# Four streams of small attention blocks on one core: all engine orders, PSUM banks and probability buffers dealt out anew, loads and stores by a table, 74 fillings for 323

**Trace summary.** How to read it: one execution, slowest core, us unless ns; L and a number is a source line. 1 busy time by engine, 2 the same in 40 slices (tenths; PEclk the granted TensorE clock), 3 DMA queues, 4 the chain that set the end, 5 groups by cost and what they waited for, 6 DMA issues and landing times.

```text
span 1055.4 us, 38728 instructions
## 1 busy us (share of the span) xinstructions
PE 997.7 (95%) x16957; PEld 721.3 (68%) x16957; DVE 793.3 (75%) x2232; ACT 635.5 (60%) x938; POOL 320.3 (30%) x389
## 2 busy tenths in 40 slices
...
DMA packets 13720, 13.59 MB, mean 13 GB/s; under 512 B 617, under 2 KB 13170, under 8 KB 13298
## 3 DMA queue, kind: packets, MB, share of 16 engines
...
## 4 chain that ended last, share of the span: by engine, by line
PE 37%; DVE 9%; ACT 5%; POOL 2%; issue 2%; POOLq 0%; ACTq 0%; DVEq 0%
PE pair L711 7%; PE pair L919 6%; PE pair L914 4%; PE pair L698 4%; PE pair L785 3%; PE pair L818 2%; PE pair L938 2%; DVE mx L1373 2%; ACT PT L1014 2%; PE pair L686 2%; ACT KQ L980 2%; PE pair L952 2%; PE pair L705 1%; PE pair L795 1%; PE pair L967 1%
## 5 line engine op out<-in xcount | busy, mean ns | idle before, releaser
L1014 ACT ACTIVATE PT<-pair 128x1024 f32<-128x1024 f32 x184 | 180.4, 1030 | 118.8 <-PE pair L919 109.4
L1373 DVE TENSOR_REDUCE mx<-pair 128x16 f32<-128x1024 f32 x184 | 218.6, 1216 | 43.1 <-PE pair L919 42.6
L919 PEld LDWEIGHTS pair<-KQ 32*128 32x128 f32 (+3 forms) x4416 | 170.5, 157 | 36.3 <-issue 3.0
L919 PE MATMUL pair<-KQ 32*128 32x128 f32 (+3 forms) x4416 | 180.1, 253 | 1.7 <-ACT PT L1014 0.6
L711 PE MATMUL pair<-xf,W_all 128*128 128x512 f32 x336 | 177.5, 624 | 2.1 <-ACT xf L980 1.2
L1400 POOL TENSOR_SCALAR ve<-mv 128x4 f32<-128x4 f32 x64 | 16.8, 263 | 486.5 <-DVE mv L1093 472.4
L980 ACT ACTIVATE KQ<-pair,c 128x512 f32<-128x512 f32 x160 | 100.5, 692 | 42.4 <-PE pair L711 41.8
L686 PE MATMUL pair<-warm 128*128 128x512 bf16 (+3 forms) x581 | 111.7, 387 | 12.8 <-DVE Y L1177 4.3
L938 PE MATMUL pair<-PT,V 128*32 128x64 f32 x5120 | 94.0, 221 | 2.2 <-ACT PT L1014 0.7
L980 ACT ACTIVATE V<-pair 64x512 f32<-64x512 f32 x128 | 79.2, 619 | 24.3 <-PE pair L818 22.6
L938 PEld LDWEIGHTS pair<-PT,V 128*32 128x32 f32 x5120 | 78.3, 110 | 22.1 <-issue 9.0
...
## 6 DMA issues: line engine op xcount, KB each, us to landing
...
```

Source lines behind the costliest of these rows:

```text
L919: last[u] = pe.matmul(banked[u // 2][:, at:at + 2 * S], stationary[rows_, seq].rearrange("p r t -> p (r t)"), moving[rows_, seq].rearrange ...
L1014: act.activation(PT[:, place, :], banks.of("B", a, s, v)[:], ACT.Exp, scale=float((D // (2 * PAIRS[a])) ** -0.5)).then_inc(*banks.drain((" ...
L1373: dve.tensor_reduce(dst, banks.of("A", a, s, v)[:].rearrange("p (u m t) -> p u m t", u=2, t=S), AX.X, ALU.max).then_inc(*banks.drain(("A", ...
```

**Timings so far.**

| what | value |
|---|---|
| measured time, median of 3 runs | 1057.02 us (1055.11 to 1057.31) |
| profiled execution's own time; its span | 1057.35 us; 1055.4 us |
| PE busy | 997.7 us (95%) |
| PE busy with fillings (L686), part of it | 111.7 us, 581 matmuls |
| DVE busy | 793.3 us (75%) |
| ACT busy | 635.5 us (60%) |
| POOL busy | 320.3 us (30%) |
| granted TensorE clock, mean | 0.994 |

**Reference program.**

```python
# L0: attention 0 (16 heads, causal, on x), attention 1 (16 heads, on ctx), MLP 128-128-128 with ReLU
x1 = layernorm(x + mha(x, x, Wq1, Wk1, Wv1, mask0, causal=True), ln1_g, ln1_b)
x2 = layernorm(x1 + mha(x1, context, Wq2, Wk2, Wv2, mask1, causal=False), ln2_g, ln2_b)
x  = layernorm(x2 + mlp(x2) * mask0, ln3_g, ln3_b)
# L1: attention 2 (16 heads, layernorm(x) on layernorm(ctx)), MLP 128-512-128 with SiLU
x  = x + attend(layernorm(x) @ Wq.T, layernorm(ctx) @ Wkv.T) @ Wo.T + bo
x  = x + silu(x @ W1.T + b1) @ W2.T + b2
# L2: attention 3 (16 heads, causal), attention 4 (16 heads, on ctx), MLP 128-512-128 with ReLU
x  = x + mha(ln1(x), ln1(x), ln1(x), causal=True);  x = x + mha(ln2(x), ctx, ctx, causal=False)
x  = x + relu(ln3(x) @ ffn_w1 + ffn_b1) @ ffn_w2 + ffn_b2
# L3: attentions 5, 6, 7 (4 heads; 5 on ctx, 6 and 7 on themselves), each with
enc = layer_norm(softmax(relu(q@Wq+bq) @ relu(k@Wk+bk).T / sqrt(32)) @ relu(v@Wv+bv) + q)
enc = leaky_relu(enc @ Wff + bff, 0.2) + enc
```

**Patch.** The five lists are replaced: PE, ACT, DVE and POOL get other orders of the same steps, other banks and other probability buffers, and SP gets a list of its own for the loads of the second group and all stores, where it had loops (the waits ahead of each transfer stay as they were). PE's list held 244 steps with fillings, 323 fillings in all; the new one holds 29 steps with 74. `values` keeps its output bank by stream and half, not by stream alone, so that two halves may be open at once. The arithmetic of every step is the same. Of the lists, the beginning, a stretch of the middle, and the new one of SP are shown.

```diff
 ORDER = {
     "PE": """
-        0.0.0 x@7+1; 0.0.1 x@6; 0.0.0 pq@7 pk@6; 0.0.3 x@5; 0.0.1 pq@4+1; 0.0.2 x@7; 0.0.1 pk@3 pv@2+1; 0.0.0 pv@6
-        first@7; 0.0.2 pq@3; 0.0.0 length@7; 0.0.3 pq@6+1; 0.0.0 maskrow@7+2; 0.0.3 pk@2; 0.0.0 A0@02; 0.0.1
...
-        0.2.2 kv@5; 0.1.3 v3; 0.2.0 A1@02; 0.1.3 t1@7+1; 0.2.2 pk@3+2 pv@6+1 x1@2; 0.2.0 maxrow@7+2; 0.2.2 fc1@6;
-        0.2.0 B0@01+1 B1@23+1 v0@1 v1; 0.2.1 q@0; 0.2.2 fc2@5; 0.2.0 t0@4 v2@1 v3; 0.2.3 kv@5; 0.2.1 pq@0; 0.2.3
-        pk@5+1; 0.2.1 A0@13+1; 0.2.0 t1@1+1; 0.2.3 pv@0; 0.3.0 o@1+3; 0.2.1 A1@12; 0.2.3 x1@0+1; 0.3.0 wo@1+1; 0.2.3
...
+        0.0.0 x@0; 0.0.1 x@1+8; 0.0.0 pq@0 pk@1 pv@2; 0.0.1 pq@0; 0.0.0 first@1+2; 0.0.2 x@2; 0.0.0 length@3; 0.0.1
+        pv@0; 0.0.0 maskrow@1; 0.0.2 pq@2; 0.0.3 x@3; 0.0.0 A0@02; 0.0.3 pv@3 pq@2; 0.0.0 A1@23; 0.0.3 pk@3; 0.0.1
...
+        maxrow@3; 0.5.0 ksum@7; 0.0.2 v2@0; 0.1.1 pv@1; 0.0.2 v3; 0.1.0 B0@23; 0.0.2 t1@0; 0.1.1 pk@1; 0.1.0 B1@13
...
+        maxrow@2; 0.2.3 pv@3; 0.1.3 t1@1; 0.2.0 B0@23; 0.5.0 maskrow@2; 0.5.2 maskrow@3; 0.2.0 B1@32 v0@0 v1; 0.2.1
+        q@1; 0.5.3 maskrow@4; 0.2.0 t0@0; 0.2.1 pq@1; 0.2.0 v2@5 v3; 0.2.1 A0@03; 0.2.0 t1@5; 0.2.3 x1@2; 0.3.0 o@3+3;
+        0.2.3 fc1@2; 0.3.0 wo@3; 0.2.3 fc2@2; 0.2.1 A1@03; 0.3.0 x@3 up0@3 up1@5; 0.2.2 q@0; 0.3.0 up2@1 up3@3; 0.2.2
...
+    "SP": """
+        1.0.0 xin; 1.0.1 xin; 1.0.3 xin; 1.0.2 xin; 1.0.0 cin; 1.0.1 cin; 1.0.2 cin; 1.0.3 cin; 0.8.0 out; 0.8.1 out;
+        0.8.2 out; 0.8.3 out; 1.8.0 out; 1.8.2 out; 1.8.1 out; 1.8.3 out
...
-                for section.group in range(1, GROUPS):
-                    for s in range(STREAMS):
+                def step(name, a, s):
+                    if name == "xin":
                         sp.wait_ge(*vec.at("sum", 1, s, ago=1))
                         sp.dma_start(Xin[s][:], x_g[section.group, s]).then_inc(*x_in[s].mark(by=16))
-                    for s in range(STREAMS):
+                    elif name == "cin":
                         sp.wait_ge(*banks.ready("pk", 5, s, ago=1))
                         sp.wait_ge(*banks.ready("pv", 5, s, ago=1))
                         sp.dma_start(C[s][:], c_g[section.group, s]).then_inc(*c_in[s].mark(by=16))
-                for section.group in range(GROUPS):
-                    for s in range(STREAMS):
+                    elif name == "out":
                         sp.wait_ge(*(vec if section.group == GROUPS - 1 else pool).at("enc", 8, s))
                         sp.dma_start(o_g[section.group, s], X[s][:]).then_inc(*x_out[s].mark(by=16))
...
                     if v % 2 == 0:
-                        outputs[s] = room("OT", a, s, v // 2)
+                        outputs[s, v // 2] = room("OT", a, s, v // 2)
```

More of the change, by code:

```diff
@@ L58 @@
[L58 to L67, removed]
@@ new lines @@
+        x1@3; 0.2.0 pk@4; 0.1.0 t0@2; 0.1.2 pq@3; 0.5.3 ksum@1; 0.1.1 A0@32; 0.1.3 pv@0; 0.5.0 pv@1; 0.1.1 A1@12;
+        0.1.0 v2@0 v3; 0.1.2 kv@1; 0.2.0 pv@0; 0.1.2 pk@1 pv@2; 0.1.0 t1@0; 0.5.2 ksum@3; 0.1.3 pk@4; 0.1.1 maxrow@1;
+        0.1.2 first@3; 0.1.1 B0@23; 0.2.3 kv@0; 0.1.3 first@1; 0.1.2 length@0; 0.1.1 B1@13; 0.1.2 maskrow@0; 0.1.1
+        v0@1 v1; 0.2.0 x1@0; 0.1.2 A0@23; 0.1.1 t0@1; 0.2.0 fc1@0; 0.1.2 A1@12; 0.2.0 fc2@0; 0.1.3 length@1; 0.2.1
+        kv@2; 0.2.2 kv@3; 0.3.1 ctx@6; 0.2.1 pk@2; 0.5.1 pv@3; 0.1.1 v2@6 v3; 0.1.3 maskrow@2; 0.3.3 ctx@7; 0.2.1
@@ new lines @@
+        v0@5 v1; 0.3.1 up1@4; 0.2.3 maxrow@5; 0.3.0 A1@01; 0.2.2 t0@6 v2@7 v3; 0.2.3 B0@12; 0.2.2 t1@6; 0.3.1 up2@7;
+        0.2.3 B1@02; 0.3.0 maxrow@6; 0.2.3 v0@2 v1; 0.3.2 o@3; 0.3.0 B0@03; 0.2.3 v2@2 v3; 0.3.2 wo@3; 0.3.1 up3@2;
+        0.3.0 v0@3 v1; 0.3.2 x@0; 0.2.3 t0@1; 0.3.0 t0@2; 0.3.2 up0@0 up1@1; 0.3.1 down@2; 0.3.2 up2@3; 0.2.3 t1@0;
+        0.3.2 up3@1; 0.3.0 B1@23; 0.3.3 o@0; 0.3.2 down@1; 0.3.1 q@0; 0.4.0 pk@2; 0.3.3 wo@3; 0.3.1 pq@0 pk@1; 0.3.3
+        x@2; 0.3.1 pv@3; 0.3.3 up1@0 up0@1; 0.3.1 A0@23; 0.3.3 up2@2; 0.3.2 q@3; 0.3.1 A1@20; 0.3.2 pv@3 pq@2 pk@6;
@@ new lines @@
+        B1@30; 0.3.3 A1@12; 0.4.0 v0@0 v1; 0.4.1 pq@1; 0.4.0 v2@4 t0@0; 0.4.2 q@5; 0.4.1 A0@13; 0.3.3 maxrow@1; 0.4.0
+        v3; 0.4.2 pq@5; 0.4.0 t1@4; 0.3.3 B0@03; 0.4.1 A1@21; 0.5.0 o@6; 0.3.3 B1@20; 0.4.1 maxrow@2; 0.5.0 wo@3;
+        0.3.3 v0@2 v1; 0.4.2 A0@03; 0.3.3 v2@4 t0@5 v3; 0.4.1 B0@01; 0.3.3 t1@4; 0.4.3 pv@6; 0.5.0 q@5; 0.4.1 B1@01
+        v0@4 v1; 0.5.0 up1@5 up3@2; 0.4.1 t0@3; 0.5.0 up0@4 up2@0; 0.4.1 v2@1 v3; 0.4.2 A1@23; 0.4.3 pk@0; 0.5.0
+        down@1; 0.4.2 maxrow@0; 0.4.1 t1@2; 0.4.3 o@3; 0.4.2 B0@23; 0.4.3 wo@0; 0.5.0 x@1; 0.5.1 o@2; 0.5.0 pk@3 pq@1;
@@ new lines @@
+        0.5.1 wo@0; 0.4.2 B1@12; 0.5.0 A0@3; 0.4.3 q@1; 0.4.2 v0@4 v1; 0.4.3 pq@5; 0.5.0 maxrow@0; 0.4.2 v2@1 t0@4;
+        0.5.1 q@2; 0.4.2 v3; 0.4.3 A0@32; 0.5.1 up0@0 up1@1; 0.4.3 A1@12; 0.5.1 up3@0; 0.4.2 t1@1; 0.5.0 B0@3; 0.4.3
+        maxrow@1; 0.5.2 o@2; 0.5.1 up2@3; 0.4.3 B0@23; 0.5.2 wo@1; 0.5.1 down@0; 0.4.3 B1@12 v0@1; 0.5.1 x@0; 0.4.3
+        v1; 0.5.1 pk@6 pq@0; 0.4.3 v2@7 v3; 0.5.0 v0@6 v1@1; 0.4.3 t0@7; 0.5.2 q@6; 0.4.3 t1@1; 0.5.1 A0@1; 0.5.2
+        up1@0 up3@1 up0@2; 0.5.1 maxrow@3; 0.5.3 o@4; 0.5.2 up2@5; 0.5.3 wo@4; 0.5.1 B0@1; 0.5.2 down@0; 0.6.0 x1@1;
@@ new lines @@
+        0.5.3 q@2; 0.5.2 x@0; 0.6.0 ff@1; 0.5.3 up0@0 up1@2 up3@1; 0.5.2 pk@0; 0.6.0 x@2 ksum@3; 0.5.3 up2@4; 0.6.0
+        maskrow@3; 0.5.1 v0@5 v1@0; 0.5.2 pq@3; 0.5.3 down@1; 0.5.2 A0@1; 0.6.0 pq@0; 0.5.3 x@1; 0.6.0 pk@4 pv@5;
+        0.5.2 maxrow@0; 0.6.1 x1@2; 0.6.0 A0@3; 0.5.2 B0@2; 0.6.1 ff@0; 0.6.0 maxrow@1; 0.5.2 v0@2 v1@3; 0.5.3 pq@1
+        pk@2; 0.6.0 B0@2; 0.5.3 A0@0; 0.6.1 ksum@2 x@3 maskrow@2; 0.6.0 v0@4 v1@5; 0.6.1 pk@3; 0.5.3 maxrow@2; 0.6.1
+        pq@0; 0.6.2 x1@1; 0.5.3 B0@3; 0.6.1 A0@0; 0.6.2 ff@2; 0.5.3 v0@3; 0.6.1 maxrow@0; 0.5.3 v1@1; 0.6.1 pv@4;
@@ new lines @@
+        0.7.0 x1@1+1; 0.6.2 x@2+3; 0.7.0 ff@1; 0.6.2 ksum@2 pq@3 maskrow@2 pk@4 pv@0; 0.6.1 B0@1; 0.7.0 x@0 ksum@1;
+        0.6.2 A0@2; 0.6.3 x1@1; 0.6.1 v0@0 v1@2; 0.7.0 maskrow@1; 0.6.2 maxrow@3; 0.6.3 ff@4; 0.7.0 pv@0; 0.6.2 B0@1;
+        0.7.0 pk@0; 0.6.3 ksum@1 x@4; 0.7.0 pq@5; 0.6.3 maskrow@1; 0.6.2 v0@2 v1@0; 0.6.3 pk@1; 0.7.0 A0@1; 0.7.1
+        x1@0; 0.6.3 pq@4; 0.7.1 ff@5+1; 0.6.3 pv@0; 0.7.0 maxrow@1; 0.6.3 A0@1; 0.7.0 B0@2+2; 0.7.1 x@0; 0.6.3
+        maxrow@1; 0.7.2 x1@2; 0.7.1 ksum@3; 0.7.0 v0@4; 0.7.1 maskrow@1; 0.7.2 ff@5; 0.7.1 pk@0; 0.7.0 v1@1; 0.7.1
@@ new lines @@
+        pv@4; 0.6.3 B0@0; 0.7.2 x@2; 0.7.1 pq@3; 0.6.3 v0@0 v1@1; 0.7.2 pk@2; 0.7.1 A0@2; 0.7.2 pv@3; 0.8.0 x1@2;
+        0.7.2 ksum@0 pq@1 maskrow@0; 0.7.1 maxrow@3; 0.8.0 ff@2; 1.0.0 x@3; 0.7.1 B0@2; 0.7.2 A0@0; 0.7.3 x1@2; 1.0.0
+        pq@3; 0.7.3 ff@2; 1.0.0 pk@0; 0.7.1 v0@1 v1@3; 1.0.0 pv@2; 0.7.3 x@3; 0.7.2 maxrow@0; 1.0.0 first@1; 0.7.2
+        B0@1; 0.7.3 ksum@0; 1.0.0 length@1; 0.7.3 pv@4 maskrow@5; 0.7.2 v0@0 v1@1; 0.7.3 pk@5; 1.0.0 maskrow@0; 0.7.3
+        pq@4; 0.8.1 x1@1; 1.0.0 A0@13; 0.8.1 ff@5; 0.7.3 A0@0; 1.0.1 x@4 pq@4 pk@0 pv@1; 1.0.0 A1@13; 0.7.3 maxrow@0;
@@ new lines @@
+        1.0.1 first@4; 0.8.2 x1@1; 0.7.3 B0@1; 1.0.1 length@0; 1.0.0 maxrow@1; 0.8.2 ff@4; 1.0.0 B0@01; 0.7.3 v0@4
+        v1@5; 1.0.2 x@6; 1.0.0 v0@4 v1; 1.0.2 pq@5; 1.0.0 t0@4; 1.0.2 pv@0; 1.0.1 maskrow@1; 1.0.2 pk@5; 1.0.0 B1@13;
+        1.0.1 A0@02; 1.0.2 first@6; 1.0.1 A1@12; 1.0.0 v2@0 v3; 1.0.2 length@1; 0.8.3 x1@6; 1.0.2 maskrow@1; 1.0.0
+        t1@0; 0.8.3 ff@2; 1.0.2 A0@23; 1.0.3 x@3; 1.0.1 maxrow@0; 1.0.3 pv@1+3; 1.0.2 A1@13; 1.0.3 pq@0 pk@1; 1.0.1
+        B0@12; 1.0.3 first@0; 1.0.1 B1@23; 1.0.3 length@0; 1.1.0 x1@1; 1.0.1 v0@2 v1 v2@0; 1.1.0 kv@1; 1.0.1 t0@2;
@@ new lines @@
+        1.0.2 maxrow@3; 1.0.3 maskrow@4; 1.1.0 pq@5 pv@1; 1.0.1 v3; 1.0.3 A0@23; 1.1.0 pk@1; 1.0.1 t1@0; 1.0.2 B0@13;
+        1.1.0 first@1; 1.0.3 A1@23; 1.0.2 v0@0 v1 B1@13; 1.1.1 x1@0; 1.1.0 length@1; 1.0.3 maxrow@4; 1.0.2 t0@5 v2@2;
+        1.1.1 kv@0 pq@4; 1.0.2 v3; 1.1.1 pv@3; 1.1.0 maskrow@2; 1.0.2 t1@0; 1.0.3 B0@23; 1.1.0 A0@01; 1.0.3 B1@31 v0@4
+        v1; 1.1.0 A1@12; 1.0.3 t0@0 v2@1 v3; 1.1.2 x1@4; 1.1.1 pk@5; 1.0.3 t1@4; 1.2.1 kv@0; 1.3.1 ctx@1; 1.1.2 kv@6;
+        1.1.1 first@5; 1.1.2 pv@0; 1.1.0 maxrow@1; 1.1.2 pk@5; 1.1.1 length@2; 1.3.2 ctx@3; 1.1.0 B0@03; 1.1.1
@@ new lines @@
+        maskrow@2; 1.3.0 ctx@4; 1.2.0 kv@3; 1.1.2 pq@5; 1.1.1 A0@13; 1.2.2 kv@4; 1.1.1 A1@21; 1.1.0 v0@0 v1; 1.1.3
+        x1@1; 1.1.0 B1@23 t0@0; 1.1.3 pq@1; 1.1.1 maxrow@2; 1.1.2 first@3; 1.1.0 v2@0 v3; 1.2.0 pk@1; 1.1.0 t1@0;
+        1.1.2 length@2; 1.1.1 B0@23; 1.1.2 maskrow@0; 1.1.3 kv@1; 1.1.1 B1@13 v0@0 v1; 1.1.2 A0@21; 1.1.1 t0@0; 1.1.3
+        pk@1; 1.1.2 A1@13; 1.1.1 v2@0 v3; 1.1.3 first@1; 1.1.1 t1@0; 1.2.1 pk@2; 1.1.2 maxrow@1; 1.1.3 pv@3; 1.2.1
+        pv@0; 1.1.3 length@1; 1.2.0 x1@2; 1.1.2 B0@23; 1.1.3 maskrow@3; 1.3.3 ctx@0; 1.2.0 fc1@1; 1.1.3 A0@13; 1.2.0
@@ new lines @@
+        pv@0; 1.2.1 x1@1; 1.1.3 A1@23; 1.1.2 v0@0; 1.2.0 fc2@1; 1.1.2 B1@13; 1.2.1 fc1@4; 1.1.2 v1 v2@5; 1.2.1 fc2@4;
```

(69 more changed lines are left out.)

400 lines of the change are left out of this document (149 added, 251 removed).

**Outcome.** Change in run time: -3.1%.

The kernel after takes 1023.46 us (median of 4 runs, 1022.43 to 1025.75) against 1056.51 us for the kernel before in the same runs (1055.11 to 1057.31). The ratio is 0.9689, with a 95% interval of 0.9671 to 0.9707: 33 us, or 3.1%, faster.

What follows compares the result with a forecast made beforehand. The prediction took PE as the bound overall, with DVE bounding attentions 1 and 2. From 1057 us it took 35 us (30 from PE-bound stretches, 5 from DVE-bound ones and the ends) to give 1022 us, between 998 and 1048.

Steps and rivals of the forecast that it cites:

- the two parts it was made of: Gain of 35 us: 30 us from fillings in PE-bound stretches, 5 us from tighter DVE-bound stretches and the two ends.
- The failed step: Attentions 1 and 2 DVE-bound, slack 4.8 and 2.5 us, granted 5 us with the ends; PE-bound stretches elsewhere granted 30 us.
- The masks of attention 5 moved in: In DVE-bound attentions 1 and 2, the new order adds DVE work, masks of attention 5; no size given.
- The price of a filling: Over all PE, 111.7 us / 323 = 0.35 us each; removing 249 frees 86 us of PE time.
- the 60 us that it placed in PE-bound stretches: Fillings outside the DVE-bound quarter of the span, 60 of 111.7 us; half, 30 us, was to come off the path.
- The clock risk: In DVE-bound stretches, longer PE waits drop the clock: a tenth at half speed adds 50 us, 1072 us; slower had chance 0.10.

**Why the total came out as forecast and its parts did not.**

The forecast was 1022 us, from 35 us won; 1023.46 us were measured. But the two parts it was made of were both wrong, and they cancelled. That the total came out so close is luck.

**The main cause is the new order, with most of the fillings gone.** Without any fillings the old order took 1052.38 us and the new one 1023.79 us: 28.6 us by order alone, where order means the engines' lists with their banks and buffers. Fewer fillings alone are not the cause: without its 323 the old order was 6.6 us faster (1052.38 for 1058.98 us). But the order alone is not enough either: with the 323 put ahead of the same steps as in the old order, the new one took 1055.72 us, 3.3 us less than the old. In the traces without fillings PE's time with no matmul fell from 100.3 to 79.1 us by the new order, and its time with one from 949.9 to 942.1.

**The failed step: where the time comes off.** The prediction said that DVE bounds attentions 1 and 2, with 4.8 and 2.5 us of slack, and gave these stretches and the two ends 5 us; 30 us were to come from the rest, where PE bounds. The traces say the reverse. I gave each matmul of work the median time from its start to the next matmul's for its form, and noted when, in us from the start, each kernel had done a share of the whole. Other ways to take the median move most entries by about 1 us, and that of the kernel before at 2/3 by up to 5; by none of them do the stretches where PE bounds gain over 4 us.

| share of PE's work done | old order, no fillings | new order, no fillings | difference | before | after |
|---|---|---|---|---|---|
| 1/12 | 124.8 | 117.1 | -7.7 | 123.9 | 116.7 |
| 1/6 | 238.1 | 218.8 | -19.3 | 234.7 | 219.2 |
| 1/3 | 408.5 | 389.6 | -18.8 | 406.9 | 390.2 |
| 1/2 | 532.7 | 515.9 | -16.8 | 535.1 | 516.7 |
| 2/3 | 739.6 | 713.2 | -26.3 | 745.3 | 712.4 |
| 5/6 | 909.6 | 882.8 | -26.8 | 915.4 | 883.9 |
| all | 1044.0 | 1015.2 | -28.8 | 1049.3 | 1017.6 |

For the order without fillings, some 19 us are won in the first 240 us and some 9 us in the second group's same stages, nothing from 240 to 530 us (2.5 us are given back there), and 2.5 us after 740. For the change itself, the last two columns, it is 15.5 us up to 1/6 and 14.5 us from 1/2 to 2/3, together 30 of 31.7 us, where 5 were granted. Between 1/6 and 1/2 the kernel after is 2.9 us quicker and from 2/3 to the end 1.2 us slower: 1.7 us where PE bounds, where 30 were expected.

**Why that step failed.** I read DVE's slack from the two densest 80 us stretches (75.20 and 77.50 us busy). DVE was less full ahead of them. These are the stretches of the kernel before around the same stages:

```profile
0.00:60.00 60.00, 49.48 (x845) 34.02 (x845) 36.60 (x79) 26.87 (x40) 11.07 (x33) 0.97 0.35 117
60.00:140.00 80.00, 74.43 (x1623) 53.84 (x1623) 68.10 (x196) 46.01 (x67) 20.45 (x24) 1.00 0.06 16
140.00:240.00 100.00, 92.43 (x1607) 63.37 (x1611) 85.56 (x267) 62.78 (x92) 44.03 (x50) 0.98 0.01 2
```

and of the kernel after:

```profile
0.00:60.00 60.00, 49.95 (x743) 32.85 (x743) 40.52 (x84) 23.55 (x36) 11.06 (x33) 0.91 0.35 117
60.00:140.00 80.00, 75.25 (x1699) 56.76 (x1695) 74.66 (x239) 57.42 (x84) 26.46 (x31) 1.00 0.06 16
140.00:240.00 100.00, 88.14 (x1842) 64.15 (x1843) 86.60 (x231) 65.33 (x94) 37.74 (x41) 0.95 0.01 3
```

Over 240 us DVE was busy for 190.3 us before (third busy column) and is for 201.8 us after. It had 49.7 us of idle time in these 240 us, not 5. Part of the 11.5 us more is only that the new order is further on by then. A fairer measure is the time to a sixth of PE's work: without fillings the old order took 238 us for it, with DVE busy for 191 and idle for 48, and the new one 219 us, with DVE busy for 189 and idle for 30. So DVE did as much, and nearly all that was won there is DVE's idle time. By 140 us the kernel after has done the statistics of attention 2's context, and its normalizing, for all four streams; the kernel before had them for 2 and 1 streams. The page "Perfetto Trace Analysis" of the Trainium skill, section Optimization Strategies, advises to work on the engines that block the path while the matmul engine waits. This trace agrees so far as PE's waits and DVE's idle time shrank together. That DVE was relieved by the early context work is not shown: moved early into the old order without fillings, with nothing else moved, that work cost 28 us.

**The masks of attention 5 moved in were no burden.** The prediction counted them against the new order. With attention 5's context work put back beside its own attention the kernel took 1032.10 us, 7 to 9 us more, and some 15 us more where the two had nearly the same clock. Moved early into the old order, together with the context work of attentions 2 and 3, it cost 28 us (1080.31 us). So it paid only as part of an order in which the rest makes room; which of the other moves make up the rest of the 28.6 us is not settled.

**The price of a filling was mis-sized.** The prediction took 0.35 us each from the busy time of all fillings, and counted half of the 60 us that it placed in PE-bound stretches as won. It also took their busy time off PE's, for 886.0 us of work and 169 us of filling or idle. But fillings overlap work: of 111.7 us busy only 51.7 were theirs alone, so work was under way for 946.0 us and 109.3 us were left. Of the 51.7 us, 34.2 went with the change. Leaving out all 323 in the old order gave 6.6 us. Between 1/6 and 1/2 of the work, the PE-bound stretch, the kernel before needed 535.1 - 234.7 = 300.4 us and the old order without fillings 532.7 - 238.1 = 294.6, about 6 us less; from 2/3 to the end they needed 304.0 and 304.4. That is some 6 us in the PE-bound stretches, where I had put 30.

**The clock risk was named, and was small.** The strongest way to the other side was a tenth of the span at half speed, 50 us. Half-speed time went from 12.4 to 36.0 us, with 28.2 us of work in it for 9.1. In the kernel after, matmuls of one form (KQ against a weight, 128x128) started every 213 ns there and every 112 ns at full speed, so about half of that time is lost: I estimate (28.2 - 9.1) / 2 = 9.6 us. Runs of one kernel show a price of this size: over 14 runs of the kernel before, the clock went from 0.997 to 0.988 and the time from 1054.98 to 1063.34 us. By that, 8.4 us for 0.009, the step from 0.994 to 0.982 in the profiled runs is 11 us, an estimate too. The Trainium skill, "TensorE: Matmul & The Clock Gate", section Terms, prices throttled time at one minus the granted share of it, here half; by it the 23.6 us more cost 11.8 us, an estimate. Of the 36.0 us, 7.8 fell on time with no matmul of work under way, which my estimate leaves out.

**Loads and stores by a table** moved nothing that the traces show: a load of `Xin` lands in 3.4 us for 3.6, a store in 2.3 for 2.3. No run changed them alone.
